# Layer 0: a head's transposed key blocks go through device memory in five transfers, where sixteen moved them inside SBUF

## The diff under test

The sixteen transfers of a head (one for each pair of partition groups) are replaced by one write of the whole k_blocks tile, 512 KB, to a tensor in device memory, a wait of SyncE until it has landed, and four reads of 128 KB, one for each group of 32 destination partitions. k_moved counts 80 a head, not 256. There is one such tensor for all heads.

```diff
-    MOVED = 16 * GROUPS * GROUPS
+    MOVED = 16 * (GROUPS + 1)
...
+        k_bounce = nc.dram_tensor("k_bounce", (GROUPS, BLK, GROUPS, NT * BLK), F32)
...
                 sp.wait_ge(k_blocked, g + 1)
+                sp.dma_start(k_bounce[:, :, :, :].rearrange("r p c n -> (r p) (c n)"),
+                             k_blocks[:, :, :, :].rearrange("p c t x -> p (c t x)")).then_inc(k_moved, 16)
+                sp.wait_ge(k_moved, MOVED * g + 16)
                 for c in range(GROUPS):
-                    for r in range(GROUPS):
-                        sp.dma_start(k_raw[c * BLK:(c + 1) * BLK, r].rearrange("p t x -> p (t x)"),
-                                     k_blocks[r * BLK:(r + 1) * BLK, c].rearrange("p t x -> p (t x)")).then_inc(
-                            k_moved, 16)
+                    sp.dma_start(k_raw[c * BLK:(c + 1) * BLK].rearrange("p r t x -> p r (t x)"),
+                                 k_bounce[:, :, c, :].rearrange("r p n -> p r n")).then_inc(k_moved, 16)
```

## The computation

```python
def _L0_attn_ref(hidden_states, qkv_w, out_w, gate_w, norm_w):
    qkv = silu(hidden_states @ qkv_w.T).reshape(b, s, h, 3, d)     # q, k, v: 1 x 32 x 1024 x 128
    def step(kv, blk):
        cq, ck, cv = blk
        scores = einsum('bhnd,bhmd->bhnm', cq, ck) * diag_decay
        intra = einsum('bhnm,bhmd->bhnd', scores, cv)
        inter = einsum('bhnd,bhde->bhne', cq * q_decay, kv)
        kv_next = kv * block_decay + einsum('bhnd,bhne->bhde', ck * k_decay, cv)
        return kv_next, intra + inter
    ...
    return sigmoid(hidden_states @ gate_w.T) * (norm_w * rms(attn)) @ out_w.T
```

## The kernel as it stood

| what | value |
|---|---|
| time, median of 3 runs (range) | 3117.12 us (3116.02 to 3117.77) |
| the profiled execution: time, span | 3121.27 us, 3119.4 us |
| PE busy over the span | 2969.7 us (95%) |
| from 30 to 1210 us (nearly all of layer 0): PE busy; DMA share | 1148.76 of 1180 us; 0.18 |
| PE's waits for k_T, from 20 to 420 us | 6.6 us in 2 waits |
| PE's waits for k_T, from 400 to 1200 us | 4.2 us in 1 wait |
| move of head 0: block transpose starts, first issue, ScalarE's copy starts | 29.56, 32.29, 43.67 us |
| move in mid layer: first issue, last issue ends, landing after issue | 414.37, 424.50 us, 1.8 us |
| the same head: ScalarE's copy to k_T, PE's scores | 426.42, 428.95 us |
| layer 1: four issues of reads from the bounce buffer | 1.73 us |
| layer 0's last matmuls before PE's last wait for k_T start | 1125.75 us |

### Profiler output for the unedited kernel

How to read it: one execution, slowest core, us unless ns; L and a number is a source line. 1 busy time by engine, 2 the same in 40 slices (tenths; PEclk the granted TensorE clock), 3 DMA queues, 4 the chain that set the end, 5 groups by cost and what they waited for, 6 DMA issues and landing times. The chain is left out here.

```text
span 3119.4 us, 56941 instructions
## 1 busy us (share of the span) xinstructions
PE 2969.7 (95%) x17632; PEld 2675.7 (86%) x17632; DVE 1933.6 (62%) x3061; ACT 1474.9 (47%) x2887; POOL 1574.7 (50%) x1075
## 2 busy tenths in 40 slices
PE   7999999999999978899999999999999999996998
PEld 7999999999999966799888898898988889885886
DVE  3445454545445455677777777777777777775565
ACT  3333333333333322566666666666666666653221
POOL 3333333333333331366666666666666666654764
PEclk9999999999999989999999999999999999998999
DMA  4112111122112101366665666666666566665551
GB/s 127 59 51 61 56 59 50 54 62 61 50 54 60 49 24 39 104 206 201 195 203 187 201 202 196 204 194 198 199 194 203 191 200 200 195 197 180 152 140 49
DMA packets 311499, 413.83 MB, mean 133 GB/s; under 512 B 35968, under 2 KB 242832, under 8 KB 311312
## 3 DMA queue, kind: packets, MB, share of 16 engines
q1 hardware_dynamic: 273728, 278.05, 31.7%
q10 hardware_dynamic: 37680, 135.02, 10.9%
q0 software_dynamic: 32, 0.02, 0.0%
HBM read 259.85 MB, written 136.31 MB: 127 GB/s over the span
## 5 line engine op out<-in xcount | busy, mean ns | idle before, releaser
L1365 ACT ACTIVATE b_prob<-b_s_ps,b_shift 128x1024 f32<-128x1024 f32 x256 | 285.4, 1115 | 479.1 <-DVE b_shift L1515 471.9
L82 PE MATMUL b_pj_kq<-b_w_hi,xT_hi 128*128 128x384 f32 x1008 | 344.5, 342 | 7.9 <-DVE b_nat L1491 6.6
L506 ACT ACTIVATE a_sig<-a_pj 128x512 f32<-128x512 f32 x192 | 114.9, 599 | 487.4 <-PE a_pj L84 487.3
L83 PE MATMUL b_pj_kq<-b_w_lo,xT_hi 128*128 128x384 f32 x1008 | 342.5, 340 | 0.0
L84 PE MATMUL b_pj_kq<-b_w_hi,xT_lo 128*128 128x384 f32 x1008 | 342.2, 340 | 0.0
L1287 POOL TENSOR_TENSOR b_pT_lo<-b_pT_lo,b_pT_hi 128x1024 fp32r<-128x1024 f32 x128 | 303.7, 2394 | 68.4 <-ACT b_pT_hi L1354 68.4
L1521 DVE STREAM_TRANSPOSE b_blocks<-b_prob 128x1024 f32<-128x1024 f32 x256 | 316.1, 1235 | 1.7 <-ACT b_prob L1365 1.7
L1287 POOL TENSOR_TENSOR pT_lo<-pT_lo,pT_hi 128x1024 fp32r<-128x1024 f32 x128 | 304.7, 2403 | 14.9 <-ACT pT_hi L1354 14.9
L82 PE MATMUL a_pj<-b_w_hi,xT_hi 128*128 128x256 f32 x1024 | 296.0, 289 | 11.3 <-DVE xT_lo L647 11.3
L1515 DVE TENSOR_REDUCE b_shift<-b_s_ps 128x1 f32<-128x1024 f32 x256 | 303.5, 1186 | 3.0 <-PE b_s_ps L84 3.0
L401 POOL TENSOR_TENSOR b_w_lo<-b_w_raw,b_w_hi 128x512 fp32r<-128x512 f32 x96 | 123.8, 1290 | 332.2 <-ACT b_w_hi L457 325.3
(11 more groups left out here) (257 smaller groups left out, 8830.7 us busy)
## 6 DMA issues: line engine op xcount, KB each, us to landing
bounce<-b_blocks ACTq DMA_DIRECT2D x256, 512.0 KB, 2.7
pT_lo<-bounce SPq DMA_DIRECT2D x512, 128.0 KB, 3.1
b_pT_lo<-bounce SPq DMA_DIRECT2D x512, 128.0 KB, 2.8
b_w_raw<-in_w SPq DMA_DIRECT2D x32, 768.0 KB, 5.7
b_w_raw<-in_w SPq DMA_DIRECT2D x95, 256.0 KB, 3.2
a_k_raw<-a_k_blocks SPq DMA_DIRECT2D x512, 32.0 KB, 1.8
a_w_raw<-in_w SPq DMA_DIRECT2D x32, 256.0 KB, 2.7
a_ow_raw<-in_ow SPq DMA_DIRECT2D x32, 256.0 KB, 3.1
```

Of the source, the lines that this page charges most:

```text
L82: pe.matmul(out, w_hi, x_hi, start=first, stop=False)
L83: pe.matmul(out, w_hi, x_lo, start=False, stop=False)
L506: act.activation(out, pj[half][:, :], ACT.Sigmoid).then_inc(sig, 1)
L1365: act.activation(prob[t % 2][:, :], s_ps[t % 2][:, :], ACT.Exp, bias=shift[:, t:t + 1], accum_out=row_sum[:, t:t + 1]).then_inc(exp_done, 1)
```

## Expected

The prediction took TensorE to bound layer 0; 8 us less waiting in heads 0, 1 and 31 plus 4 us of recovered clock made 12 us, giving 3105 us, with a range of 3100 to 3111 us.

## Timing with the edit

About level: a run takes 0.28% less time than it did.

| | before | with the change |
|---|---|---|
| time, median of 8 runs (range) | 3116.57 us (3113.31 to 3119.48) | 3108.27 us (3105.91 to 3112.72) |
| ratio, 95% interval | | 0.9972 (0.9963 to 0.9982) |
| the profiled execution: time, span | 3121.27, 3119.4 us | 3105.91, 3103.9 us |
| PE's waits for k_T, from 0 to 1200 us | 10.8 us in 3 | 3.4 us in 2 |

The kernel is 8.3 us faster by the medians. The two profiled executions lie 15.4 us apart, nearly twice that, so a difference read from this pair of traces has to be followed stretch by stretch.

The account below looks back on a forecast made before the run.

Parts of the forecast that it names:

- What bounds the layer: Layer 0: TensorE bounds it, busy 1148.76 of 1180 us; between the three waits the move is hidden, a faster one gives nothing.
- The memory traffic: Layer 0: traffic grows by 1 MB a head where the DMA share is 0.18, touching nothing on the path.
- Head 1 and head 31: Before their scores: head 1's TensorE wait of 1.79 us disappears; head 31 loses ScalarE's 2.2 us of waits for expert weights.
- Head 0: Before head 0's scores: TensorE's wait of 4.78 us shrinks by about 4, the write landing after 2.7 us.
- The clock term: Score matmuls behind the three waits: about 1.7 us each return in heads 0 and 1, perhaps 1 in head 31; 4 us.
- the 8 forecast: TensorE's waits for keys before the scores of heads 0, 1 and 31: together 8 us less.
- The slower outcome: Layer 0: moves take 15 us, keys 1 us late in 30 heads, clock falling, about 3150 us; slower by over 0.2%: 0.04.

## Afterwards

### Why the prediction came out as it did

**The main cause.** The kernel became 8.3 us faster (ratio 0.9972, 0.9963 to 0.9982; timed again 0.9964, 0.9950 to 0.9978) because TensorE waits less for the transposed keys in three heads of 32. Its waits before the scores of heads 0, 1 and 31 fell from 10.8 to 3.4 us, and with them went most of the matmuls at half clock behind them. With only those three heads changed the ratio was 0.9960 (0.9948 to 0.9973); with only the other 29 changed it was 1.0003 (0.9994 to 1.0012).

**What bounds the layer: right.** The prediction said that TensorE bounds layer 0 and that the move is hidden in the heads between. Between head 1 and head 30 the two traces moved apart by 0.02 us, and TensorE was busy for all of the 1012 us looked at.

**The memory traffic: right.** It was to touch nothing: 70 GB/s in place of 55 there, with TensorE busy throughout (0.5 MB a head more, where the prediction had 1 MB), and a ratio of 1.0003 with only those heads changed.

**Head 1 and head 31: right, head 31 a little too small.** Head 1's wait of 1.79 us was to go and went. Head 31's was to lose the 2.2 us for which ScalarE waited for expert weights behind the move on SyncE's queue; it fell by 2.8 us, to 1.43, and ScalarE's waits for the loads were gone. Head 1's wait hangs on how SyncE's program is laid out. In the two kernels with the loop as it was and sixteen transfers, their issues took 11.78 and 11.44 us and TensorE's gap was 1.79 and 1.73 us (the second filled with other matmuls). In the two with the same transfers but the loop's first pass written out, they took 10.61 and 10.58 us and the wait was 0.46 and 0.43 us. Why the issues are slower in the loop no run shows.

**Head 0: too large.** The wait was to shrink by about 4 us, on a write that lands after 2.7 us as layer 1's do. It shrank by 2.85 us. The write landed 4.1 us after its issue, since two weight loads of 256 KB had been handed to the same queue in the 1.3 us before. With the move placed ahead of the loads it was issued 1.5 us sooner, landed after 2.6 us, and TensorE waited no more for head 0's keys; over all 32 heads the median landing was 2.6 us and not 4.0. So this was the mis-sized term: a landing time is the queue's as much as the transfer's.

**The clock term: the mechanism right, its size too small, and not a constant.** The prediction gave 1.7 us each for heads 0 and 1 and 1 us for head 31, 4 us in all. In the first pair of traces it was 1.4, 1.8 and 2.1 us, together 5.2, which is the 12.6 us of layer 0 less the 7.4 of waits. That the clock falls for want of work was shown by putting matmuls into the waits: with the keys as late as ever, the eight score matmuls took 1.16 us in all three heads and not 1.9 to 2.1. The size differs from one execution to the next. From head 31's first scores to the LayerNorm it took 37.1 to 37.2 us in the four traces where the clock held, 38.5 to 38.7 us in three where it fell, and 40.8 us in the one the prediction was made from. There the half clock lasted 9.3 us behind the start of the scores, in the three others about 3. Between the two halves of head 0's scores it was 8.1, 8.3 and 9.3 us where the clock fell, against 6.6 to 6.8 where it held.

**The time.** 3105 us was forecast and 3108.27 us measured; the gain was to be 12 us, and 5.6 to 11.5 us is what the first comparison allows, 6.9 to 15.6 us the second. So 12 us is just too large by the first and within the interval of the second. That layer 0's 12.6 us in the first pair of traces lie so near to 12 is partly luck: the waits gave 0.6 us less than the 8 forecast and the clock 1.2 us more than the 4. And the sum was read from a long execution: at 3121.27 us it took 4.7 us more than the median of its kernel, and its half clock behind head 31 cost 2 us more than in three other traces. The slower outcome, keys too late in each of 30 heads at 3150 us, did not occur: TensorE waited in none of them. Its price was low as well: at 1 us a head, 30 us, it left nothing for the clock that it had fall in each.

**Not settled:** how much of the difference between the two comparisons is chance. The code behind layer 0 took 1940.8 to 1955.4 us in eight traces, and no run here shows what decides it. For the same reason the worth of the clock in the whole time is open: the kernel with matmuls in the waits ended layer 0 7.0 us sooner in its trace, and its time was the same (ratio 0.9997, 0.9987 to 1.0007).

### What to carry to other kernels

A transfer that is hidden in the steady state of a loop still shows at its ends, where the work that hides it is missing: list the waits of the bounding engine by place, and price a faster transfer by those few alone. Take the landing time of a new transfer from one that stands behind the same loads in its queue, not from the median of a like shape elsewhere. When the gain looked for is of the size by which executions differ, a term read from a single trace may belong to that execution only.

### What the runs showed of the hardware

The granted clock does not follow the length of the wait alone. Each line is a wait of TensorE and the time that the eight score matmuls behind it took; 1.16 us is their time behind a wait at full clock:

| wait | matmuls behind it |
|---|---|
| 4.78, 4.63, 4.63, 4.32, 4.21 us | 2.08, 2.06, 2.08, 2.08, 2.07 us |
| 1.93, 1.78, 1.78 us (head 0) | 1.16 us each |
| 1.79 us (head 1) | 1.90 us |
| 1.42 to 1.43 us (head 31, five traces) | 2.08, 2.07, 1.16, 1.16, 1.16 us |
| 0.19 to 0.65 us (five, three of them behind the added matmuls) | 1.16 us each |

Windows of the full change's two traces behind head 31's wait, the first trace and then the second (the clock is the third number from the end):

```profile
1119.00:1121.00 2.00, 1.19 (x5) 1.19 (x6) 1.09 (x2) 2.00 (x5) 2.00 (x3) 0.65 0.00 0
1121.00:1123.00 2.00, 2.00 (x8) 1.35 (x6) 0.69 (x1) 1.03 (x2) 2.00 (x2) 0.50 0.00 0
```

```profile
1119.00:1121.00 2.00, 1.53 (x11) 1.38 (x11) 1.08 (x3) 2.00 (x4) 2.00 (x3) 1.00 0.00 0
1121.00:1123.00 2.00, 1.13 (x6) 0.70 (x5) 1.05 (x2) 0.69 (x2) 2.00 (x3) 1.00 0.00 0
```

The same kernel, the same wait: 1.2 GHz in one execution, 2.4 GHz in the other. The Trainium skill, page "TensorE: Matmul & The Clock Gate", section "Part 1: The HAM clock gate", has the clock at one of two levels; the two traces agree, with 0.50 and 1.00. It also has the number of slow matmuls at a kernel's start differ from run to run; here the same holds in mid kernel, behind a wait.

How long a fallen clock stays down differs too. The same work behind head 31's wait of 4.2 or 4.3 us, from 3 us behind the start of the scores, first the kernel before, then the one with only heads 2 to 30 changed:

```profile
1133.35:1136.35 3.00, 2.13 (x6) 1.53 (x6) 0.81 (x2) 0.00 (x0) 1.39 (x2) 0.50 0.00 0
1136.35:1139.35 3.00, 3.00 (x13) 2.71 (x12) 1.39 (x3) 0.00 (x0) 0.00 (x0) 0.50 0.00 0
```

```profile
1131.42:1134.42 3.00, 2.13 (x12) 1.54 (x11) 1.38 (x2) 0.00 (x0) 1.26 (x2) 0.94 0.00 0
1134.42:1137.42 3.00, 2.77 (x15) 2.02 (x14) 2.37 (x5) 0.00 (x0) 0.00 (x0) 1.00 0.02 5
```

An issue on SyncE's queue for one of the sixteen transfers took 0.59 us, for one of the four reads 0.43 us. Single issues in the first pass of the loop took up to 1.84 us, and up to 1.12 us in the same moves with that pass written out.
